# Block-diagonal attention: scores in 32-column strips and weighted values in 32-row strips of the TensorE array

## The edit

The scores of a tile become four products of one sequence each (128 rows by 32 columns of weights, 32 streamed columns), whose results lie in partitions 0, 32, 64 and 96 on, so that all scores of a unit fill 128x128 instead of 128x512. The weighted values of a tile become four products, each with 32 rows of `vt` as weights (128 columns) and 32 streamed columns, and each sequence position `b` of the tile writes a PSUM bank of its own: banks 4 to 7, columns 0 to 127. These are the banks s, o, x0 and x1, so there are new waits: `attend` waits for the output additions of the unit before, and the scores wait for the readers of the attention output. The mask and its product shrink from 128 to 32 columns a tile. `t1`, `go_hi` and `go_lo` hold the tokens ordered by (b, t, n), and the output projection streams them back in token order.

```diff
--- before.py
+++ after.py
@@ -77,8 +77,11 @@
         def sb(name, shape, dt=F32, scope=ctx):
             return scope.enter_context(nc.sbuf_tensor(name, shape, dt))
 
-        banks = [ctx.enter_context(nc.psum_tensor(f"bank{n}", [P, NT], F32)) for n in range(8)]
+        psum = ctx.enter_context(nc.psum_tensor("bank", [P, 8, NT], F32))
+        banks = [psum[:, n, :] for n in range(8)]
         bank_q, bank_k, bank_g, bank_v, bank_s, bank_o, bank_x0, bank_x1 = banks
+
+        o_banks = psum[:, 4:8, 0:P].rearrange("p b (t n) -> p b t n", n=SEQ)
         bank_out = [bank_x0, bank_x1]
         bank_rank = [bank_s, bank_g]
         bank_f = [bank_s, bank_o, bank_x0, bank_x1]
@@ -112,10 +115,10 @@
         w_lo[0] = sb("w_lo0", [P, 4, HID], F32R, att)
         mixw = sb("mixw", [P, TILES, P], F32, att)
         gath = sb("gath", [P, TILES, SEQ], F32, att)
-        sm = sb("sm", [P, NT], F32, att)
+        sm = sb("sm", [P, P], F32, att)
         w_hi[1] = sb("w_hi1", [P, 4, HID], F32R, att)
         w_lo[1] = sb("w_lo1", [P, 4, HID], F32R, att)
-        mb = sb("mb", [P, 2, P + 1], F32, att)
+        mb = sb("mb", [P, 2, SEQ + 1], F32, att)
         qt = sb("qt", [P, NT], F32, att)
         kt = sb("kt", [P, NT], F32, att)
         vt = sb("vt", [P, TILES, 2 * D], F32, att)
@@ -224,6 +227,10 @@
 
         x_tiles = acc[:, :, :].rearrange("p k (a n) -> p (k a) n", n=HID)
 
+        def in_order(by_batch):
+
+            return by_batch[:, :].rearrange("p (b t n) -> p t b n", b=P // SEQ, n=SEQ)
+
         def three(pe, dst, w_h, w_l, x_h, x_l, first, last):
 
             pe.matmul(dst, w_h, x_h, start=first, stop=False)
@@ -435,9 +442,12 @@
                 pe.wait_ge(v_sil, 2 * v)
                 wait(pe, t1_done, u)
                 wait(pe, sq_done, u)
+                wait(pe, out_acc, 4 * u)
                 for t in range(TPC):
-                    mm = pe.matmul(bank_o[:, col(t)], vt[:, c * TPC + t, col(par)], sm[:, col(t)],
-                                   start=True, stop=True)
+                    for b in range(P // SEQ):
+                        rows = slice(b * SEQ, (b + 1) * SEQ)
+                        mm = pe.matmul(banks[4 + b][:, col(t, SEQ)], vt[rows, c * TPC + t, col(par)],
+                                       sm[rows, col(t, SEQ)], start=True, stop=True)
                 mm.then_inc(o_done, 1)
 
             def project_out(u, par, n):
@@ -448,7 +458,7 @@
                 if not isinstance(g, int) or g > 1:
                     pe.wait_ge(out_acc, g - 1)
                 three(pe, bank_out[n % 2][:, :], w_hi[par][:, O, col(n)], w_lo[par][:, O, col(n)],
-                      go_hi[:, :], go_lo[:, :], True, True).then_inc(out_done, 1)
+                      in_order(go_hi), in_order(go_lo), True, True).then_inc(out_done, 1)
 
             def unit(i, j, mixing=False):
                 u, c, par, h, m = 8 * i + j, j % 4, j // 4 % 2, 2 * i + j // 4, i + j // 8
@@ -485,8 +495,14 @@
                 pe.wait_ge(q_sil, u + 1)
                 pe.wait_ge(k_sil, u + 1)
                 wait(pe, s_masked, u)
+                if j > 0:
+                    pe.wait_ge(t1_done, u)
+                    pe.wait_ge(sq_done, u)
                 for t in range(TPC):
-                    mm = pe.matmul(bank_s[:, col(t)], kt[:, col(t)], qt[:, col(t)], start=True, stop=True)
+                    for b in range(P // SEQ):
+                        at = slice(t * P + b * SEQ, t * P + (b + 1) * SEQ)
+                        mm = pe.matmul(bank_s[b * SEQ:(b + 1) * SEQ, col(t, SEQ)], kt[:, at], qt[:, at],
+                                       start=True, stop=True)
                 mm.then_inc(s_done, 1)
                 if j > 0:
                     project_out(u - 1, bpar, 2)
@@ -530,6 +546,8 @@
             attend(UNITS - 1, 4 * (HEADS // 2), 1, NC - 1)
             pe.wait_ge(s_masked, UNITS)
             pe.wait_ge(g_tanh, UNITS)
+            pe.wait_ge(t1_done, UNITS)
+            pe.wait_ge(sq_done, UNITS)
             for g in range(NG):
                 if g == 1:
                     sum_squares(NC - 1)
@@ -701,7 +719,8 @@
             def square(u):
                 act.wait_ge(o_done, u + 1)
                 wait(act, sq_added, u)
-                act.activation(sq[:, :], bank_o[:, :], ACT.Square).then_inc(sq_done, 1)
+                act.activation(sq[:, :].rearrange("p (t b n) -> p b t n", b=P // SEQ, n=SEQ), o_banks,
+                               ACT.Square).then_inc(sq_done, 1)
 
             def unit(i, j, ahead=True, extra=None):
                 u, c, par, h, m = 8 * i + j, j % 4, j // 4 % 2, 2 * i + j // 4, i + j // 8
@@ -724,7 +743,9 @@
                 act.wait_ge(g_done, u + 1)
                 wait(act, t1_done, u)
 
-                act.activation(tg[:, :], bank_g[:, :], ACT.Tanh, scale=0.5).then_inc(g_tanh, 1)
+                act.activation(tg[:, :].rearrange("p (b t n) -> p t b n", b=P // SEQ, n=SEQ),
+                               bank_g[:, :].rearrange("p (t b n) -> p t b n", b=P // SEQ, n=SEQ), ACT.Tanh,
+                               scale=0.5).then_inc(g_tanh, 1)
 
             mix_his(0, (0, 1))
             v_hi_half(0, 0)
@@ -905,9 +926,9 @@
 
             def mask_s(u, par):
                 dve.wait_ge(s_done, u + 1)
-                dve.tensor_tensor(sm[:, :].rearrange("p (t n) -> p t n", t=TPC),
-                                  bank_s[:, :].rearrange("p (t n) -> p t n", t=TPC),
-                                  mb[:, par, 0:P].unsqueeze(1).to_broadcast([P, TPC, P]),
+                dve.tensor_tensor(sm[:, :].rearrange("p (t n) -> p t n", n=SEQ),
+                                  bank_s[:, 0:P].rearrange("p (t n) -> p t n", n=SEQ),
+                                  mb[:, par, 0:SEQ].unsqueeze(1).to_broadcast([P, TPC, SEQ]),
                                   ALU.mult).then_inc(s_masked, 1)
 
             def gate_o(u, par, c):
@@ -915,13 +936,15 @@
 
                 dve.wait_ge(g_tanh, u + 1)
                 dve.wait_ge(sq_done, u + 1)
-                dve.scalar_tensor_tensor(out=t1[:, :], in0=tg[:, :], scalar=1.0, in1=bank_o[:, :],
-                                         op0=ALU.add, op1=ALU.mult).then_inc(t1_done, 1)
+                dve.scalar_tensor_tensor(out=t1[:, :].rearrange("p (b n) -> p b n", n=P),
+                                         in0=tg[:, :].rearrange("p (b n) -> p b n", n=P), scalar=1.0,
+                                         in1=psum[:, 4:8, 0:P], op0=ALU.add, op1=ALU.mult
+                                         ).then_inc(t1_done, 1)
                 dve.wait_ge(t1_done, u + 1)
-                dve.tensor_scalar(go_hi[:, :], t1[:, :], mb[:, par, P:P + 1], None, ALU.mult
+                dve.tensor_scalar(go_hi[:, :], t1[:, :], mb[:, par, SEQ:SEQ + 1], None, ALU.mult
                                   ).then_inc(goh_done, 1)
                 dve.wait_ge(goh_done, u + 1)
-                dve.scalar_tensor_tensor(out=go_lo[:, :], in0=t1[:, :], scalar=mb[:, par, P:P + 1],
+                dve.scalar_tensor_tensor(out=go_lo[:, :], in0=t1[:, :], scalar=mb[:, par, SEQ:SEQ + 1],
                                          in1=go_hi[:, :].bitcast(F32), op0=ALU.mult, op1=ALU.subtract
                                          ).then_inc(go_done, 1)
                 dve.tensor_tensor(sq_acc[:, ck(c)], sq_acc[:, ck(c)], sq[:, :], ALU.add
@@ -1142,10 +1165,7 @@
     slope = base ** (np.arange(HEADS, dtype=np.float32) + 1) * factor
     diff = np.arange(SEQ)[None, :] - np.arange(SEQ)[:, None]
     one = np.where(diff >= 0, np.exp(-slope[:, None, None] * np.maximum(diff, 0)), 0.0) * 0.5
-    full = np.zeros((HEADS, P, P), np.float32)
-    for b in range(P // SEQ):
-        full[:, b * SEQ:(b + 1) * SEQ, b * SEQ:(b + 1) * SEQ] = one
-    return full
+    return np.tile(one.astype(np.float32), (1, P // SEQ, 1))
 
 
 def kernel(**inputs):
```

## What the kernel has to compute

```python
qkv = silu(hidden_states @ qkv_w.T)            # q, k, v per head, 128 wide
scores = einsum('bhnd,bhmd->bhnm', cq, ck) * diag_decay     # n, m run over 32 tokens
intra = einsum('bhnm,bhmd->bhnd', scores, cv)
# kv starts at 0 and a sequence has one block, so out = intra
xf = attn * rsqrt(mean(attn * attn, -1) + 1e-5)             # over all heads
return (sigmoid(hidden_states @ gate_w.T) * norm_w * xf) @ out_w.T
```

## Where the time went without the edit

| | |
|---|---|
| time, median of 3 (lowest to highest) | 2636.84 us (2635.46 to 2637.75) |
| span of the profiled execution | 2641.8 us |
| TensorE matmuls busy | 2608.0 us, 99% of the span |
| TensorE weight loads busy | 2240.1 us, 85% |
| VectorE busy | 1248.4 us, 47% |
| ScalarE busy | 643.5 us, 24% |
| granted TensorE clock | 9 tenths or more in each of 40 slices |

### Profiler output for the unedited kernel

How to read it: one execution, slowest core, us unless ns; L and a number is a source line. 1 busy time by engine, 2 the same in 40 slices (tenths; PEclk the granted TensorE clock), 3 DMA queues, 4 the chain that set the end, 5 groups by cost and what they waited for, 6 DMA issues and landing times.

```text
span 2641.8 us, 36152 instructions
## 1 busy us (share of the span) xinstructions
PE 2608.0 (99%) x14248; PEld 2240.1 (85%) x14248; DVE 1248.4 (47%) x1870; ACT 643.5 (24%) x1105; POOL 182.1 (7%) x185
## 2 busy tenths in 40 slices
PE   7999999999999999999999999999999999999998
PEld 6888888888888888888888888888888788888887
DVE  3444343434343534353434344444444865555558
ACT  3222222222222222222222222222222432222223
POOL 3000000000000000000000000000000441111111
PEclk9999999999999999999999999999999999999999
DMA  3010000000000000000000000001002232111122
GB/s 124 17 30 17 25 17 25 21 25 17 25 17 25 29 13 29 17 25 17 30 12 30 17 25 17 25 17 29 17 9 80 72 84 58 56 52 56 52 70 72
DMA packets 39379, 91.84 MB, mean 35 GB/s; under 512 B 6320, under 2 KB 6704, under 8 KB 38192
## 3 DMA queue, kind: packets, MB, share of 16 engines
q1 hardware_dynamic: 30384, 65.37, 8.0%
q0 software_dynamic: 8960, 25.98, 3.4%
HBM read 87.13 MB, written 4.19 MB: 35 GB/s over the span
## 4 chain that ended last, share of the span: by engine, by line
PE 96%; DVE 3%; issue 1%; DMA 0%; ACT 0%; POOL 0%; SPq 0%; ACTq 0%; DVEq 0%
PE bank L230 28%; PE bank L229 28%; PE bank L231 28%; PE bank L489 4%; PE bank L439 4%; PE bank L414 1%; DVE acc L992 1%; PE bank L556 0%; DVE res L1133 0%; PE bank L641 0%; DVE td L1093 0%; DVE acc L985 0%; DVE res L1131 0%; DVE sq_acc L980 0%; DVE fw_lo L1041 0%
## 5 line engine op out<-in xcount | busy, mean ns | idle before, releaser
L229 PE MATMUL bank<-hx_hi,w_hi 128*128 128x512 f32 x1536 | 614.9, 400 | 0.0
L231 PE MATMUL bank<-hx_hi,w_lo 128*128 128x512 f32 x1536 | 608.5, 396 | 0.0
L230 PE MATMUL bank<-hx_lo,w_hi 128*128 128x512 f32 x1536 | 608.4, 396 | 0.0
L932 DVE TENSOR_TENSOR acc<-acc,bank 128x512 f32<-128x512 f32 x512 | 352.0, 688 | 472.8 <-PE bank L231 468.5
L918 DVE SCALAR_TENSOR_TENSOR t<-tg,bank 128x512 f32<-128x512 f32 x128 | 88.1, 688 | 646.7 <-ACT sq L704 646.7
L231 PEld LDWEIGHTS bank<-hx_hi,w_lo 128*128 128x128 f32 x1536 | 289.1, 188 | 70.7
L230 PEld LDWEIGHTS bank<-hx_lo,w_hi 128*128 128x128 f32 x1536 | 289.2, 188 | 62.2 <-issue 0.5
L229 PEld LDWEIGHTS bank<-hx_hi,w_hi 128*128 128x128 f32 x1536 | 289.4, 188 | 61.9 <-issue 0.5
L229 PE MATMUL bank<-v_hi,hx_hi 128*128 128x256 f32 x1024 | 293.6, 287 | 7.7 <-issue 7.7
L230 PE MATMUL bank<-v_lo,hx_hi 128*128 128x256 f32 x1024 | 290.5, 284 | 0.0
L231 PE MATMUL bank<-v_hi,hx_lo 128*128 128x256 f32 x1024 | 290.2, 283 | 0.0
(11 more groups left out here) (123 smaller groups left out, 3675.1 us busy)
## 6 DMA issues: line engine op xcount, KB each, us to landing
raw<-head_w_dram SPq DMA_DIRECT2D x128, 256.0 KB
fraw<-ffn_w_dram SPq DMA_DIRECT2D x33, 256.0 KB
raw_v<-v_w_dram SPq DMA_DIRECT2D x16, 512.0 KB
acc<-x_tok_dram SPq DMA_DIRECT2D x4, 1024.0 KB, 4.8
out_dram<-res SPq DMA_DIRECT2D x16, 256.0 KB, 2.0
lt<-x_t_dram SPq DMA_DIRECT2D x3, 1024.0 KB, 9.2
mb<-misc_dram POOLq DMA_DIRECT2D x32, 64.5 KB, 2.1
lraw<-b_w_dram,fidx POOLq DMA_INDIRECT x88
```

The costliest lines, as they stand in the source:

```text
L229: pe.matmul(dst, w_h, x_h, start=first, stop=False)
L230: pe.matmul(dst, w_h, x_l, start=False, stop=False)
L231: return pe.matmul(dst, w_l, x_h, start=False, stop=last)
L932: dve.tensor_tensor(acc[:, n, ck(c)], acc[:, n, ck(c)], bank_out[n % 2][:, :], ALU.add).then_inc(out_acc, 1)
```

## Forecast, written ahead of the run

TensorE was taken to bound the attention stage, with 230 us at stake in the two groups. Scores at 0.5 us and values at 0.8 us, from 0.90 us each, gave 64 us less: 2573 us, range 2500 to 2870.

## On the chip

The edit cost 2.3% of the run time.

The changed kernel takes 2696.56 us (median of 4, 2691.30 to 2700.61) against 2636.45 us before: ratio 1.0229, 95% interval 1.0215 to 1.0244, so it is slower by 60 us. The span of its profiled execution is 2689.5 us; that execution is the fastest of its runs.

A forecast was written before the change was run, and what follows sets the result against it.

The forecast's parts named there:

- TensorE bounds the kernel where the change acts: Attention stage: TensorE is 96% of the chain of waits, and the two changed matmul groups hold about 4% each.
- instruction overhead: Score groups: it, not the quarter of streaming (0.23 us), was to hold the group at about 0.5 us.
- the forecast gain of 64 us: Both changed groups together: 0.5 us less per unit over 128 units, 64 us in all.
- Scores: 0.90 us was to become 0.5 us: Score group of each unit: strips work at the same time and each pass loads only 32 columns of weights.
- Weighted values: 0.90 us was to become 0.8 us: Weighted-values group of each unit: 32 passes still load 128 weight columns, but loads into different row strips overlap enough.
- Entering and leaving the strips under 0.1 us: Changed matmul groups on TensorE: changing into and out of strips was taken to cost under 0.1 us.
- The strongest way to slower: Weighted values: row-strip loads go one after another, 3.5 us for 32, about 2920 us in all; slower overall had chance 0.40.
- The new waits on the borrowed banks: Attention stage: they wait on evacuations that end long before, with 2.7 us spare before go_lo's first matmul, so cost nothing.

## Review

### Why the prediction was wrong

The main cause of the 60 us is TensorE's loop, not its matmuls. The loop body of 8 units grew from 704 to 1088 matmul passes and was no longer held, so that it was fetched again in every pass. At each of 14 jumps back about 2.8 us went by from one matmul to the next, where 0.235 us are usual, and after some of them TensorE worked for 3.4 us at half clock. With the loop written out, and nothing else changed, the kernel fell from 2696.6 to 2643.3 us; with the loop body of the old kernel made three times as long, and no strip in it, that kernel rose from 2635.9 to 2654.6 us. The Trainium skill, page "Runtime: NRT & Kernel Launch", section "Instruction fetch mechanics", says that a taken branch to a target outside of a window of two pages of 16 KiB forces a fetch of the target page before execution goes on. The traces agree on the branch, with 14 gaps at 14 jumps, and not on the window: the body of 704 passes has 1489 recorded instructions, where the written-out kernel loaded one packet of 16 KB for about 255 of them, so it is nearly six packets long, and it was held without one gap. The measurement decides. The same section of the Trainium skill gives TensorE room for 2048 instructions. With only one kind of product in strips the body has 896 passes and 1889 recorded instructions, and it was not held, so here the limit lies between 1489 and 1889.

- **"TensorE bounds the kernel where the change acts" held.** It is 96% of the chain of waits before and after.
- **The cost of the jumps was missing.** The prediction listed streaming, weight loads, mode changes and waits. It named instruction overhead only as a price of each pass, and never asked what four times as many passes in two groups do to the loop body. They were worth 53 us. Against the forecast of 2573 us the kernel took 124 us more: these 53 us, 54 us for the weighted values and 12 us for the scores (both below), and 5 us that no term accounts for. The jumps alone would have left 11 us of the forecast gain of 64 us; it took the values' miss as well to turn it into a loss.
- **Scores: 0.90 us was to become 0.5 us; it became 0.59 us.** Strips at work together were the right mechanism, but instruction overhead does not hold them: eight fours of 32 ns are 0.26 us, close to the quarter of the old streaming (0.23 us), and most of the rest goes into entering and leaving the strips. With the score strips alone (the weighted values again as full products, of other values but of the sizes of before) and no jumps the kernel took 2600.3 us, 36 us less than before, where 51 us had been forecast for this term.
- **Weighted values: 0.90 us was to become 0.8 us; it became 1.22 us.** Without jumps, the kernel with both kinds of strips took 43.0 us more than with the score strips alone, where 13 us less had been forecast for this term. The loads into different row strips do overlap. The recorded starts (ns from one pass to the next, in one group of each kind, from the step into the group to the step behind it) come in fours:

```
values: 327, 6 7 7 112, 7 6 7 92, 6 7 7 91, 7 7 6 92, 7 6 7 92, 6 7 7 91, 7 7 6 92, 7 6 7, 201
scores: 326, 7 6 7 33, 6 7 7 11, 7 7 6 12, 7 6 7 12, 6 7 7 11, 7 7 6 12, 7 6 7 12, 6 7 7, 125
```

  Four passes of the values start within 20 ns, but each four takes 112 ns, as one full 128-column pass did before (111 ns). So the eight fours cost 0.9 us, what the eight full passes cost, and there is nothing to gain. The scores load 32 columns of weights, and their fours take 32 ns. That the number of weight columns makes this difference fits both, but is not shown: the groups also differ in that one uses row strips and the other column strips, and no run separates the two.
- **"Entering and leaving the strips under 0.1 us" was too low.** The step into either group is 0.33 us instead of 0.23 us, and the step out 0.20 us (values) or 0.13 us (scores) instead of 0.03 us. That is 0.2 to 0.27 us a group. It is most of the 0.33 us that the values lose, and it takes part of what the scores could save.
- **The strongest way to slower was another one.** It had the row-strip loads one after another, 3.5 us a group and 2920 us in all, which lay outside of the prediction's own range (2500 to 2870 us). They overlapped; the group takes 1.02 us from its first pass to the next matmul. That the measured time falls into that range is luck: 53 us of it come from a cost that was not on the list.
- **The new waits on the borrowed banks cost nothing, as forecast.** The gated output is ready 2.9 us before its first matmul starts, and with the loop written out TensorE does not wait once between 190 and 2020 us.

With the loop written out in both kernels the change adds 6 us (2643.3 against 2637.2 us), where the forecast was 64 us less; with the loop it adds 60 us.

Why the sum of the profiled execution (46 us for gaps and half-clock stretches) is below the difference of the medians (53 us) can be read from the granted clock: the four runs of the changed kernel took 2691.3 us at a mean granted clock of 0.995 (the one profiled), 2694.6 at 0.994, and 2698.6 and 2700.6 at 0.992. By an estimate from these, 0.003 of 2690 us is 8 us, of the 9.3 us between the first and the last, which fits slower runs that spent more time at half clock. All seven runs with the loop written out have 0.999.

Not settled: where between 704 and 896 passes the body stops being held; why the half-clock stretches follow only some gaps (six in the profiled execution of the changed kernel, nine with the score strips alone); and what fills a gap, as the packet in it took 0.9 us and the gap adds 2.5 us.

### What to carry to other kernels

Before splitting matmuls in a hardware loop, count the instructions of the body: if it stops being held, each jump back costs about 2.5 us (2.2 to 3.1 in the four kernels that had such gaps) and may bring a stretch at half clock that costs 1.7 us, which the profile shows as "issue" waits of TensorE and as packets of the instruction queue in a stretch that had none. Write the loop out, or keep the body short. Prefer strips along the columns that are loaded as weights: four passes of 32 such columns took 32 ns, four of 32 rows by 128 columns still 112 ns, as one full pass, and each change into and out of strips took 0.2 to 0.27 us.

### What was not expected of the hardware

Passes in different strips start 6 to 7 ns apart, in column strips and in row strips. A written-out loop of 15 x 1088 passes is fetched without one gap (122 packets of 16 KB in 1780 us), so a straight run of instructions cost nothing here where a jump did. After three of the four jumps in the three times longer body a second gap of 0.9 to 1.3 us between starts came 4.2 to 5.3 us after the first one began.
